# Graph convolution in a fused two-layer kernel: transposing all four row blocks of the weighted adjacency in 32x32 blocks instead of two of them on TensorE

## The diff under test

All four row blocks of `delta` are transposed on VectorE in 32x32 blocks; the TensorE transposes of row blocks 0 and 1 are gone. The blocks are handled as two pairs of rows. For each pair eight groups go by transfer and eight by ScalarE copy (sixteen copies a step, where there were four). The parts of `at` for rows 0 and 1 are made after products 7 (high) and 8 (low) instead of after 4 and 6, and GpSimd's order of row splits and diagonal masks is altered to fit. The moments of the next x1 are taken one product later, and the stores and loads of the output and x1 rows 2 and 3 are issued between the transfers of the two pairs.

```diff
-        AT_AFTER = {4: 0, 6: 1}
         HB = 32
-        HOPS = [(i, o) for i in range(P // HB) for o in range(P // HB) if i != o]
+        HOPS = [(i, (i + d) % (P // HB)) for d in (1, 2) for i in range(P // HB)]
+        MOVES = [(i, (i + d) % (P // HB)) for d in (0, 3) for i in range(P // HB)]
         BLOCKED_AFTER = {1: 2, 2: 3}
-        STAY_AFTER, HI_AFTER = 5, 10
-
-        landed_weights = hand_over.probs_or_u[:, 0:2, :]
+        MOVED_AFTER = {1: (0, 0, 4), 2: (0, 4, 8), 3: (1, 0, 4), 4: (1, 4, 8)}
+        HI_AFTER, LO_AFTER = {7: (0, 1)}, {8: (0, 1)}
+
+        def landed_weights(pair):
+
+            return hand_over.probs_or_u[:, 2:4, :] if pair == 0 else hand_over.probs_or_u[:, 0:2, :]
...
-            def store(i, q, following):
-                for r in range(R):
+            def store(i, q, following, rows=range(R)):
+                for r in rows:
                     if not following and q == 1 and r >= SHARED_ROWS:
                         sp.wait_ge(last_done, r - SHARED_ROWS + 1)
                     else:
@@ -1071,24 +1075,31 @@
                     if following:
                         load_x1(i * 2 + 2 + q, q, r)
 
-            def hop_weights(e):
-
-                sp.wait_ge(blocked, e * 2 + 2)
+            def hop_weights(e, pair):
+
+                sp.wait_ge(blocked, e * R + 2 * pair + 2)
                 sp.wait_ge(at_lo, e * R)
-                sp.wait_ge(u_mm, e * R + R)
-                sp.wait_ge(u_neg, e * R + R)
+                if pair == 0:
+                    sp.wait_ge(h_lo_ready, e * C + C)
+                else:
+                    sp.wait_ge(u_mm, e * R + R)
+                    sp.wait_ge(u_neg, e * R + R)
                 for b_in, b_out in HOPS:
-                    sp.dma_start(square_blocks(landed_weights, cols(b_out, HB), b_in),
-                                 square_blocks(delta[:, 2:4, :], cols(b_in, HB), b_out)).then_inc(hopped, 16)
+                    sp.dma_start(square_blocks(landed_weights(pair), cols(b_out, HB), b_in),
+                                 square_blocks(delta[:, 2 * pair:2 * pair + 2, :], cols(b_in, HB), b_out)
+                                 ).then_inc(hopped[pair], 16)
 
             def pair(i, leading, following):
                 for s in range(STEPS):
                     e = i * STEPS + s
-                    if s == 0 and leading:
-                        store(i - 1, 1, True)
-                    if s == STEPS - 1:
-                        store(i, 0, following)
-                    hop_weights(e)
+                    done = (i, 0) if s == STEPS - 1 else (i - 1, 1) if s == 0 and leading else None
+                    more = following if s == STEPS - 1 else True
+                    if done:
+                        store(*done, more, range(2))
+                    hop_weights(e, 0)
+                    if done:
+                        store(*done, more, range(2, R))
+                    hop_weights(e, 1)
...
                     split_rows(e, 2)
                     split_rows(e, 3)
+                    split_rows(e, 4)
                     mask_diagonal(e, 0)
-                    split_rows(e, 4)
+                    split_rows(e, 5)
                     mask_diagonal(e, 1)
-                    split_rows(e, 5)
                     split_rows(e, 6)
                     if s == 0 or (s == STEPS - 1 and following):
                         rstd_of_x(i * 2 + (1 if s == 0 else 2))
+                    split_rows(e, 7)
                     mask_diagonal(e, 2)
-                    split_rows(e, 7)
                     mask_diagonal(e, 3)
...
                 if c == 0:
                     pe.wait_ge(z_ready, e * R + R)
-                if c < 2 and e > 0:
-                    pe.wait_ge(at_hi, e * R - R + 1 + c)
-                    pe.wait_ge(at_lo, e * R - R + 1 + c)
+                if c == 0:
+                    pe.wait_ge(h_lo_ready, e * C)
                 if c == 2:
...
                     last.then_inc(rows_mm, 1)
-                    if k in AT_AFTER:
-                        transpose_delta(e, AT_AFTER[k])
                     if k in chunks:
                         transpose_chunk(chunks[k])
-
-            def transpose_delta(e, r):
-                pe.wait_ge(delta_ready, e * R + r + 1)
-                pe.wait_ge(h_lo_ready, e * C + C)
-                for k in range(R):
-                    last = nc.tensor.transpose(ps_t[r % 2][:, cols(k)], delta[:, r, cols(k)], ident[:, :])
-                last.then_inc(at_mm, 1)
...
+                        act.wait_ge(at_lo, e * R - R + 2)
...
             def split_weights(e, r):
 
-                if r < 2:
-                    act.wait_ge(at_mm, e * 2 + r + 1)
-                    if r == 0:
-                        act.wait_ge(mixed_mm, e * R)
-                    source = ps_t[r][:, :]
-                else:
-                    act.wait_ge(hopped, (e + 1) * len(HOPS) * 16)
-                    act.wait_ge(stayed, (e + 1) * (P // HB))
-                    source = landed_weights[:, r - 2, :]
-                act.activation(at[:, r, 0], source.rearrange("p (k q) -> p k q", k=R), ACT.Copy).then_inc(at_hi, 1)
+                act.wait_ge(hopped[r // 2], (e + 1) * len(HOPS) * 16)
+                act.wait_ge(stayed, (e * 2 + r // 2 + 1) * len(MOVES))
+                if r == 0:
+                    act.wait_ge(mixed_mm, e * R)
+                act.activation(at[:, r, 0], landed_weights(r // 2)[:, r % 2, :].rearrange("p (k q) -> p k q", k=R),
+                               ACT.Copy).then_inc(at_hi, 1)
...
-            def stay_weights(e):
-
-                act.wait_ge(blocked, e * 2 + 2)
-                act.wait_ge(at_lo, e * R)
-                act.wait_ge(u_mm, e * R + R)
-                act.wait_ge(u_neg, e * R + R)
-                for b in range(P // HB):
-                    act.activation(square_blocks(landed_weights, cols(b, HB), b),
-                                   square_blocks(delta[:, 2:4, :], cols(b, HB), b), ACT.Copy).then_inc(stayed, 1)
+            def move_weights(e, pair, first, end):
+
+                if first == 0:
+                    act.wait_ge(blocked, e * R + 2 * pair + 2)
+                    act.wait_ge(at_lo, e * R)
+                    if pair == 0:
+                        act.wait_ge(h_lo_ready, e * C + C)
+                    else:
+                        act.wait_ge(u_mm, e * R + R)
+                        act.wait_ge(u_neg, e * R + R)
+                for b_in, b_out in MOVES[first:end]:
+                    act.activation(square_blocks(landed_weights(pair), cols(b_out, HB), b_in),
+                                   square_blocks(delta[:, 2 * pair:2 * pair + 2, :], cols(b_in, HB), b_out), ACT.Copy
+                                   ).then_inc(stayed, 1)
...
-                        if k == STAY_AFTER:
-                            stay_weights(e)
                         if m != SELF:
                             split_rows(e, SPLIT.index((r, m)))
-                        if k in AT_AFTER:
-                            split_weights(e, AT_AFTER[k])
-                        if k == HI_AFTER:
-                            split_weights(e, 2)
-                            split_weights(e, 3)
+                        if k in MOVED_AFTER:
+                            move_weights(e, *MOVED_AFTER[k])
+                        for r_hi in HI_AFTER.get(k, ()):
+                            split_weights(e, r_hi)
                         if s == 0 and not leading and k in CHUNK_AFTER:
                             chunk_hi(CHUNK_AFTER[k])
+                    split_weights(e, 2)
+                    split_weights(e, 3)
...
-                source = ps_t[r][:, :] if r < 2 else landed_weights[:, r - 2, :]
-                nc.vector.tensor_tensor(at[:, r, 1], source.rearrange("p (k q) -> p k q", k=R),
-                                        at[:, r, 0].bitcast(F32), ALU.subtract).then_inc(at_lo, 1)
+                nc.vector.tensor_tensor(at[:, r, 1], landed_weights(r // 2)[:, r % 2, :].rearrange(
+                    "p (k q) -> p k q", k=R), at[:, r, 0].bitcast(F32), ALU.subtract).then_inc(at_lo, 1)
...
                     weigh(i, e, q, 2)
+                    block_weights(e, 0)
+                    block_weights(e, 1)
                     weigh(i, e, q, 3)
                     nxt = (i, 1) if s == 0 else (i + 1, 0) if s == STEPS - 1 and following else None
                     for k in range(1, len(PRODUCTS)):
@@ -1644,14 +1645,14 @@
                             take_diagonal(e, min(k, R) - 1)
                         if k <= R:
                             left[k]()
-                        if k in AT_AFTER:
-                            split_weights(e, AT_AFTER[k])
                         if k in BLOCKED_AFTER:
                             block_weights(e, BLOCKED_AFTER[k])
+                        for r_lo in LO_AFTER.get(k, ()):
+                            split_weights(e, r_lo)
                         if nxt:
```

(17 more changed lines are left out.)

## What the kernel has to compute

```python
def layer(h, params):
    wl, b_l, ws, b_s, wr, b_r, g, beta = params
    u = jnp.einsum('bid,bjd->bij', h, h) / temper
    a = jax.nn.softmax(u, axis=-1)
    delta = a * adjacency_matrix
    attn = delta / (jnp.sum(delta, axis=-1, keepdims=True) + 1e-10)
    hl = h @ wl.T + b_l
    hs = h @ ws.T + b_s
    hr = h @ wr.T + b_r
    diag_a = jnp.diagonal(attn, axis1=1, axis2=2)
    ctx = jnp.einsum('bij,bjd->bid', attn * upper, hl) + diag_a[..., None] * hs + jnp.einsum('bij,bjd->bid', attn * lower, hr)
    mean = ctx.mean(-1, keepdims=True)
    var = ctx.var(-1, keepdims=True)
    o = (ctx - mean) / jnp.sqrt(var + LN_EPS) * g + beta
    return (jax.nn.relu(o), None)
out, _ = jax.lax.scan(layer, hidden_state, (Wl, bl, Ws, bs, Wr, br, ln_w, ln_b))
```

## Where the time went without the edit

| what | value |
| --- | --- |
| time, median of 3 | 2337.28 us (2337.05 to 2337.42) |
| profiled execution, its own time | 2337.03 us |
| its span | 2335.2 us |
| granted TensorE clock, mean | 0.998 of full speed |
| busy over the span: TensorE, VectorE, ScalarE, GpSimd | 99%, 78%, 65%, 43% |
| busy from 1110 to 2300 us (1190 us): TensorE, VectorE, ScalarE, GpSimd | 1180.9, 922.4, 530.4, 665.2 us |
| transposes of `delta` on TensorE (L1279), whole span | 256, in groups of 4 |
| low part of four weight blocks on VectorE (L1526), one | 0.69 us |
| high part of four weight blocks on ScalarE (L1378), one | 0.58 us from PSUM, 0.62 us from SBUF |
| low part of one row block on GpSimd (L1171), mean | 1.05 us |
| copy of one 32-partition group on ScalarE (L1392), mean | 0.41 us |
| 32x32 transposition of one row block on VectorE (L1532), mean | 0.70 us |

### Profiler output for the unedited kernel

The page is one execution under the profiler, slowest core; times in us unless marked ns, Lnnn a source line. Parts: engine busy times, 40 slices in busy tenths (PEclk is TensorE's granted clock), DMA queues, the critical chain, the costliest instruction groups (busy, mean ns, idle before and its releaser), DMA issues.

```text
span 2335.2 us, 55151 instructions
## 1 busy us (share of the span) xinstructions
PE 2305.9 (99%) x19258; PEld 2120.7 (91%) x19258; DVE 1811.3 (78%) x4502; ACT 1510.3 (65%) x3431; POOL 996.6 (43%) x1055
## 2 busy tenths in 40 slices
PE   9999999999999999998999999999999999999998
PEld 7888888888888888887999999999999999999998
DVE  6777787777777887777778778687787786877867
ACT  5889999888899998887434444444444444444443
POOL 3222333123223322230446555555574655655655
PEclk9999999999999999999999999999999999999999
DMA  7456656655566566563313021121120211202101
GB/s 202 105 143 157 168 150 151 150 135 128 139 159 168 148 152 152 135 151 91 109 28 85 9 63 49 33 58 37 39 73 8 77 37 30 83 12 59 53 15 34
DMA packets 228145, 220.41 MB, mean 94 GB/s; under 512 B 122912, under 2 KB 168480, under 8 KB 227872
## 3 DMA queue, kind: packets, MB, share of 16 engines
q1 hardware_dynamic: 226272, 215.64, 36.6%
q10 hardware_dynamic: 1600, 1.25, 0.3%
HBM read 78.39 MB, written 25.17 MB: 44 GB/s over the span
## 4 chain that ended last, share of the span: by engine, by line
PE 48%; DVE 3%; issue 1%; DMA 0%; POOL 0%; DVEq 0%; SPq 0%; POOLq 0%
PE b_ps_rows L1266 13%; PE b_ps_mixed L1266 12%; PE b_ps_mixed L1298 12%; PE ps_scores_or_u L39 8%; PE b_ps_t L1242 1%; PE b_ps_t L1279 1%; PE ps_scores_or_u L1256 1%; DVE x_or_mixed L1544 1%; DVE z_or_y L1579 1%; DVE b_bn_m L1551 1%; DMA z_or_y<-in_L_gnn_Wr_dram 0%; DVE h_lo L1473 0%; DVE h_lo L1469 0%; DVE b_mv_m L1556 0%; PE b_ps_mixed L1228 0%
## 5 line engine op out<-in xcount | busy, mean ns | idle before, releaser
L683 ACT ACTIVATE probs_or_u<-probs_or_u,a_neg_max 128x512 f32<-128x512 f32 x768 | 554.6, 724 | 54.4 <-DVE a_neg_max L851 41.4
L522 PE MATMUL a_ps_probs_t<-ident,probs_or_u 128*128 128x128 f32 x3072 | 461.9, 273 | 3.7 <-ACT a_probs_t L676 2.0
L522 PEld LDWEIGHTS a_ps_probs_t<-ident,probs_or_u 128*128 128x128 f32 x3072 | 370.1, 140 | 87.0 <-issue 16.6
L676 ACT ACTIVATE a_probs_t<-a_ps_probs_t 128x512 f32<-128x512 f32 x592 | 351.1, 593 | 66.2 <-PE a_ps_probs_t L522 65.9
L1171 POOL TENSOR_TENSOR b_rows<-b_full,b_rows 128x384 fp32r<-128x384 f32 x256 | 267.8, 1049 | 229.1 <-ACT b_rows L1365 229.1
L1365 ACT ACTIVATE b_rows<-b_full 128x384 fp32r<-128x384 f32 x256 | 134.2, 524 | 325.1 <-DVE b_full L1520 324.6
L511 PE MATMUL ps_scores_or_u<-a_stack 128*128 128x512 f32 x764 | 335.1, 439 | 1.4 <-DVE a_neg_max L851 1.2
L851 DVE CUSTOM_DVE_ANT_0 probs_or_u<-ps_scores_or_u,neg_adj_or_x 128x512 f32<-128x512 f32 x384 | 261.2, 686 | 90.9 <-PE ps_scores_or_u L511 79.6
L851 DVE CUSTOM_DVE_ANT_0 probs_or_u<-ps_scores_or_u,a_neg_adj_odd 128x512 f32<-128x512 f32 x384 | 261.0, 686 | 81.9 <-PE ps_scores_or_u L511 80.2
L410 POOL TENSOR_TENSOR x_or_mixed<-x_or_mixed,x_res_or_z 128x384 f32<-128x384 f32 x60 | 61.0, 1017 | 452.5 <-DVE x_or_mixed L800 452.5
L1298 PE MATMUL b_ps_mixed<-b_rows,b_at 128*128 128x384 f32 x1152 | 241.8, 340 | 0.0
(11 more groups left out here) (170 smaller groups left out, 5932.7 us busy)
## 6 DMA issues: line engine op xcount, KB each, us to landing
a_stack<-qk_or_adj SPq DMA_DIRECT2D x752, 128.0 KB, 2.6
adj_or_delta<-in_adj_dram SPq DMA_DIRECT2D x16, 1024.0 KB, 9.5
qk_or_adj<-in_adj_dram SPq DMA_DIRECT2D x16, 1024.0 KB, 5.5
x_res_or_z<-in_x_dram SPq DMA_DIRECT2D x16, 768.0 KB, 5.3
x_dram<-x_or_mixed SPq DMA_DIRECT2D x64, 192.0 KB, 2.5
probs_or_u<-adj_or_delta SPq DMA_DIRECT2D x384, 32.0 KB, 2.0
out_dram<-z_or_y SPq DMA_DIRECT2D x64, 192.0 KB, 2.2
x_or_own<-in_x_dram SPq DMA_DIRECT2D x15, 768.0 KB, 6.7
```

Source lines behind the costliest of these rows:

```text
L522: last = nc.tensor.transpose(ps_probs_t[u % 2][:, cols(k)], probs[:, u % 4, cols(k)], ident[:, :])
L676: act.activation(probs_t[:, u % RING, :, :], ps_probs_t[u % 2][:, :].rearrange("p (k q) -> p k q", k=R), ACT.Copy).then_inc(pt_by_act, 1)
L683: act.activation(probs[:, n % 4, :], probs[:, n % 4, :], ACT.Exp, scale=-1.0, bias=neg_max[:, n:n + 1], accum_out=row_sum[:, par, r, h:h + ...
```

## Timing with the edit

New time over old: 1.0155, so slower.

The kernel after the change takes 2374.09 us (2372.89 to 2375.59, four runs), the one before 2337.35 us on the same chip. The ratio is 1.0155, with a 95% interval of 1.0138 to 1.0173. The forecast was 2338 us, between 2325 and 2350.

The account below looks back on a forecast made before the run. TensorE was taken to bound the convolution, busy 1180.9 of 1190 us. Gain 29.4 us, loss about 31 and 3, some 3 back from vanishing waits: about zero, so 2338 us, between 2325 and 2350.

Parts of the forecast that it names:

- the gain: TensorE's stream: four transposes cost 0.46 us, so eight fewer in each of 32 steps save 29.4 us.
- the wait for `z`: TensorE's feature transposes: factor 2.4 to 3.1 us later, so a 1.8 to 2.5 us wait in fifteen steps, 27 to 37 us.
- the row splits: The other seventeen steps: they keep their 0.92 us, less perhaps 0.2 for row splits that land late; about 3 us lost.
- waits that would vanish: TensorE in the convolution: some 3 us come back from waits of TensorE that vanish.
- The forecast's own rival: GpSimd chain starts sooner or `z` has more to spare, wait under 1 us in fifteen steps: 2322 us; faster had chance 0.30.

## Review

### Why the prediction was wrong

**The main cause.** Taking eight transposes a step off TensorE was worth its 29.4 us, but it moved the weights of row blocks 0 and 1 into a chain that ends later than TensorE needs it: sixteen ScalarE copies make the high parts late, and two GpSimd masks then stand ahead of the row splits and of the factor for the next x1. TensorE waited 35.3 us for row splits and 27.7 us for `z`, where it had waited for neither, and the kernel took 2374.09 us instead of 2337.35. With the masks of row blocks 0 and 1 cut to one 32-column product each and the last four copies put behind the high parts, everything else of the change in place, it took 2313.96 us, 0.9897 of before; with the masks cut short alone 2327.75 us, with the copies put behind alone 2354.26 us.

**Right: the gain.** Four transposes were priced at 0.46 us by the distance between two product starts, 29.4 us in all. The kernel with the masks cut short and the four copies put behind confirms it: the one kind of step that shows no wait of TensorE, neither there nor before, is 0.92 us shorter, and the whole time is met within 1.4 us when this is taken off in every step behind the first and the remaining and vanished waits are added. The recorded 0.27 us of one transpose, times 256, would have given 70 us. The Trainium skill, in "TensorE: Matmul & The Clock Gate", Part 4, gives about 275 ns for a 128x128 transpose in one kernel's context; the recorded duration here agrees with it (272 ns), but the cost in the stream was 0.115 us each, and the measured distance decides.

**Right in number, partly by luck: the wait for `z`.** The forecast was 1.8 to 2.5 us in each of fifteen steps, 27 to 37 us; the trace shows 27.7 us in 15 waits. But the chain was longer than it was summed: in a traced step the factor for the next x1 started 7.9 us after the bias addition of product 8, not 6.2 to 6.9, and so 4.1 us later than before instead of 2.4 to 3.1. The wait stayed small because TensorE was itself 1.2 us late by then, held up by the row splits; that part of the same lateness is counted under them.

**Wrong: the row splits.** The step that failed is the one that let the seventeen steps without a next x1 keep their 0.92 us, "less perhaps 0.2 for row splits that land late", 3 us in all. The row splits landed late in nearly every step behind the first, twice, 61 times in all, for 35.3 us. By the prediction's own durations row split 5 ends 3.9 to 4.6 us and row split 6 6.3 to 7.0 us after the bias addition of product 8. TensorE, where nothing holds it up, starts mix 0 at 4.5 us and needs row split 6 at about 6.6. So there was no margin, and the prediction did not set the one against the other. Measured in a traced step, the splits ended at 5.0 and 7.8 us, by two things. The first: ScalarE was busy without a gap for 10.4 us, and the first high part kept VectorE waiting 0.89 us; the prediction allowed about 0.7 for this ahead of `z` and next to nothing ahead of the mixes. This lateness alone is worth 19.8 us: with the last four of the sixteen copies moved behind the high parts, the same work on every engine, the kernel took 2354.26 instead of 2374.09 us. The second: the two masks and two row splits of GpSimd take 5.6 us from the start of the first mask to the start of the factor (1722.36 to 1727.97) where 4.8 had been summed; the first mask pair took 1.75 us and the later row split 1.45 us, against 1.43 and 1.02 elsewhere. With the two masks cut short there was no wait for row splits at all.

**Wrong: the first step.** The forecast had no term for it. The first of the 32 steps ends 6.4 us later and, from its own first product, is 7.6 us longer. TensorE waits there for the low parts of the second layer's weights (4.9 us), for bias additions (1.7) and for `z` (1.2), none of which it did before. With the last four copies put behind the high parts, or with two copies a step instead of sixteen, 1.7 and 2.0 us of the 7.6 went; the cause of the rest is not settled.

**Wrong: waits that would vanish.** Some 3 us were to come back from waits of TensorE that vanish. Its old waits, those for the low part of the features (`h_lo`), stayed in the kernel after the change (8.8 us against 9.2); with the masks cut short they went.

The sum of what was measured, on the 2337.4 us of before: 28.5 off (the gain of the 31 steps behind the first), 35.3 for row splits, 26.5 for `z` in these steps, 6.4 for the later end of the first step and 0.4 off for `h_lo` give 2376.7 us; 2374.1 was measured. The forecast's own rival, that the gain would be kept and the time fall to 2322 us, would have needed a wait for `z` of under 1 us and next to none for row splits.

### What to carry to other kernels

When work leaves an engine that is 99% busy, follow the data it made to the next place where that engine needs it, and count the margin there: a chain that ends just in time by the sum of its durations should be priced as late by what its queues can add, in every step. Whether the gain has turned into waits can be shown by putting the removed work back idle: of 29.4 us put back here, 19.7 vanished in waits. Look at the granted clock before a run is read as a failure of its idea: with one mask put behind row split 6, the waits of TensorE came out some 6 us shorter in all, but in six steps the clock was at 0.50 for about 3 us, and the time was 2377.8 us instead of 2374.1. What stands ahead of the urgent instruction in an in-order queue can matter more than how much work the engine has: sixteen copies with four of them moved behind take the same time as two (2354.3 and 2354.8 us).

### What the runs showed of the hardware that was not expected

VectorE and GpSimd stretched each other. VectorE's two low-part splits of rows 2 and 3 took 2.11 us while GpSimd's row split 6 took 1.45 us beside them; apart from one another they take 1.28 and 1.02:
```profile
1726.32 2.11 DVE L1525 TENSOR_TENSOR b_at<-probs_or_u,b_at 128x512 fp32r<-128x512 f32 x2
```
Over the kernel the mean low part of rows 2 and 3 rose from 0.68 us each to 0.98 and 1.45 us. Both of its inputs lay in SBUF before as well; what is new is that GpSimd is at mask 1 and at row splits 6 and 7 at that time. The Trainium skill, in "SBUF — State Buffer", section "Who interferes with whom", says that a VectorE instruction with two SBUF inputs contends with a GpSimd instruction that reads SBUF, and one with at most one SBUF input, outside the 2-port modes, does not. The trace agrees with both: before the change, a low part of row 0, with one input in PSUM, took 0.69 us beside row splits of 1.0 us each, neither longer than elsewhere. With the masks of row blocks 0 and 1 cut short, which takes this work of GpSimd earlier, row split 6 took 1.02 us and these low parts 0.78 and 0.68 us; what the meeting alone costs the kernel was not measured by itself.

ScalarE's 32-partition copies did not overlap: eight took 3.48 us, 0.435 us each at a recorded 0.414, while two 128x512 copies of 0.616 us took 1.14. The Trainium skill, in "ScalarE: Activation LUTs", section "What ACT_TABLE_LOAD costs", says that back-to-back ACTIVATEs overlap by about 93 ns; the larger copies agree with it, the 32-partition ones do not.
